# One transformer layer with exact split products on eight cores: high parts first, new schedules, four granules of the last group turned by DMA, and weight loads issued by ScalarE

## The diff under test

- Every product is issued in parts. TensorE first does all high-by-high products of a job, waiting only for the high parts, then those with the low weights, then those with the low data. Before, the three products stood together and waited for all parts.
- The high part of the last group's W_O goes to `wk_s` and that group's z to `qT`, instead of `wo_s` and `zT`. The jobs "za" and "oa", which began the last group's z and output products, are gone; the output product of groups 2 and 3 is one job per 128 rows.
- Granules 0 to 3 of the last group are turned by flips and waves (16 more DMAs) instead of jobs ("t", 0 to 2, 3), which were 10 TensorE transposes.
- The 12 weight loads of groups 1 to 3 are issued from ScalarE's list, not SyncE's.
- The reciprocals of the row sums are transposed by VectorE and stored with four DMAs per group instead of one, so that the sharing product reads them in plain order. Bias, gamma and beta are loaded by one DMA.
- All five lists are in a new order, and the warm matmuls go from 106 to 71. The loads of x and of the first weights are reordered, and the rows and the low parts of the start are dealt out to other engines.

```diff
 TENSOR = (
-    ("warm", 54), ("x", 4), ("warm", 28, 1), ("q", 0, 0), ("q", 1, 0), ("x", 2), ("warm", 8, 2), ("qk", 0, 0),
-    ("warm", 8, 3), ("qk", 1, 0), ("x", 0), ("qk", 3, 0), ("qk", 2, 0), ("x", 1), ("x", 3), ("warm", 8, 4), ("s", 0, 0), ...
+    ("warm", 60), ("x", 4), ("warm", 11, 1), ("x", 1), ("q", 1, 0), ("q", 0, 0), ("x", 0), ("qk", 3, 0),
+    ("qk", 2, 0), ("qk", 1, 0), ("qk", 0, 0), ("x", 2), ("x", 3), ("s", 2, 0), ("s", 6, 0), ("s", 7, 0), ("s", 4, 0),
...
-    ("t", 8, 3), ("t", 7, 3), ("z", 0, 2), ("t", 0, 3), ("u", 1, 0, 3), ("t", 1, 3), ("t", 2, 3), ("u", 1, 1, 3),
-    ("u", 0, 1, 3), ("u", 0, 0, 3), ("o", 2), ("za",), ("z", 0, 3), ("z", 1, 3), ("bw",), ("oa",), ("o", 0, 3),
-    ("o", 1, 3), ("xf", 0), ("xf", 1), ("ff", 0), ("ff", 1),
+    ("z", 1, 2), ("z", 0, 2), ("t", 7, 3), ("t", 6, 3), ("t", 8, 3), ("u", 0, 1, 3), ("u", 1, 1, 3), ("u", 0, 0, 3),
+    ("u", 1, 0, 3), ("o", 0, 2), ("z", 0, 3), ("z", 1, 3), ("o", 1, 2), ("o", 1, 3), ("o", 0, 3), ("bw",), ("xf", 1),
+    ("xf", 0), ("ff", 1), ("ff", 0),
 )
 SYNC = (
...
-    ("load", "v", 1), ("wave", 1, 0, 0), ("wave", 1, 2, 0), ("wave", 1, 1, 0), ("load", "q", 3), ("wave", 1, 3, 0),
-    ("invout", 0), ("load", "o", 1), ("invin", 0), ("load", "k", 3), ("wave", 0, 3, 1), ("wave", 0, 2, 1),
+    ("load", "o", 0), ("wave", 1, 1, 0), ("wave", 1, 3, 0), ("wave", 1, 2, 0), ("wave", 1, 0, 0), ("small",),
+    ("invout", 0), ("wave", 0, 3, 1), ("wave", 0, 1, 1), ("wave", 0, 0, 1), ("wave", 0, 2, 1), ("invin", 0),
...
+        def load_weights(engine, which, G):
+            if G > 0:
+                wait_split(engine, which, G - 1)
+            engine.dma_start(RAW[which][:, :, :], SRC[which][G]).then_inc(w_in[which], 16)
+
+        def parts_of(which, G):
+            return wk_s if (which, G) == ("o", LAST) else PARTS[which]
...
             def scores_of(g, G):
...
+                for kd in range(KD):
+                    if n % GRAN == 0:
+                        pe.wait_ge(jhi_ready, max(split_no["qk", k, G] for k in (kd, KD + kd)) + 1)
+                    part(HIGH, kd, first=kd == 0)
                 if n % GRAN == 0:
                     pe.wait_ge(job_taken, max(job["qk", k, G] for k in range(4)) + 1)
                 if G == 0:
                     pe.wait_ge(job_taken, max(job["x", p] for p in range(g // 2 + 1)) + 1)
...
                 for kd in range(KD):
-                    for c0, c1 in pieces:
-                        mm = split_product(scores[:, n % 2, c0:c1], ...)
+                    mm = part(LOW_WEIGHT + LOW_DATA, kd, last=kd == KD - 1)
                 mm.then_inc(scores_ready, 1)
```

More of the change, by code:

```diff
@@ L37 @@
 TENSOR = (
[14 rows of a table removed]
[14 rows of a table added]
 )
 SCALAR = (
[L54 to L68, removed]
@@ L69 @@
-    ("high", "v", 2), ("exp", 5, 3), ("exp", 0, 3), ("u", 0, 1, 2), ("exp", 6, 3), ("table", "sqrt"), ("exp", 7, 3),
[3 rows of a table removed]
-    ("u", 0, 0, 3), ("high", "o", 3), ("zhi", 0, 3), ("zhi", 1, 3), ("std", 5), ("rows", 5), ("std", 6), ("xf", 0),
-    ("xf", 1),
+    ("std", 4), ("rows", 4), ("std", 1), ("high", "q", 0, 1), ("high", "q", 0, 0), ("x", 4), ("x", 1), ("std", 0),
+    ("q", 1, 0), ("load", "q", 1), ("high", "k", 0, 1), ("high", "k", 0, 0), ("q", 0, 0), ("std", 2), ("x", 0),
+    ("rows", 2), ("load", "k", 1), ("std", 3), ("qk", 3, 0), ("qk", 2, 0), ("qk", 1, 0), ("qk", 0, 0), ("x", 2),
@@ new lines @@
+    ("x", 3), ("table", "exp"), ("exp", 2, 0), ("high", "q", 1), ("high", "v", 0), ("exp", 6, 0), ("high", "k", 1),
+    ("load", "q", 2), ("exp", 7, 0), ("load", "v", 1), ("q", 0, 1), ("exp", 4, 0), ("load", "k", 2), ("exp", 0, 0),
+    ("q", 1, 1), ("high", "q", 2), ("exp", 1, 0), ("t", 1, 0), ("exp", 5, 0), ("load", "q", 3), ("qk", 3, 1),
+    ("exp", 3, 0), ("qk", 0, 1), ("qk", 2, 1), ("qk", 1, 1), ("high", "k", 2), ("q", 1, 2), ("t", 2, 0), ("q", 0, 2),
+    ("t", 0, 0), ("high", "q", 3), ("exp", 3, 1), ("hip", 1, 1, 0), ("u", 0, 1, 0), ("exp", 2, 1), ("exp", 0, 1),
@@ new lines @@
+    ("hip", 1, 3, 0), ("u", 0, 0, 0), ("load", "k", 3), ("hip", 1, 2, 0), ("load", "o", 1), ("exp", 1, 1),
+    ("hip", 1, 0, 0), ("exp", 5, 1), ("exp", 7, 1), ("exp", 4, 1), ("u", 1, 1, 0), ("hip", 0, 0, 1),
+    ("hip", 0, 1, 1), ("exp", 6, 1), ("u", 1, 0, 0), ("qk", 1, 2), ("qk", 0, 2), ("qk", 3, 2), ("qk", 2, 2),
+    ("high", "k", 3), ("zhi", 1, 0), ("exp", 1, 2), ("high", "v", 1), ("hip", 1, 2, 1), ("zhi", 0, 0), ("exp", 3, 2),
+    ("hip", 1, 3, 1), ("load", "v", 2), ("hip", 1, 0, 1), ("high", "o", 1), ("exp", 5, 2), ("u", 0, 1, 1),
@@ new lines @@
+    ("hip", 1, 1, 1), ("exp", 4, 2), ("q", 0, 3), ("exp", 2, 2), ("q", 1, 3), ("exp", 0, 2), ("load", "o", 2),
+    ("exp", 6, 2), ("u", 0, 0, 1), ("qk", 2, 3), ("exp", 7, 2), ("qk", 1, 3), ("hip", 0, 1, 2), ("u", 1, 0, 1),
+    ("hip", 0, 0, 2), ("u", 1, 1, 1), ("qk", 3, 3), ("qk", 0, 3), ("zhi", 0, 1), ("exp", 3, 3), ("high", "v", 2),
+    ("hip", 1, 0, 2), ("zhi", 1, 1), ("exp", 2, 3), ("exp", 0, 3), ("hip", 1, 1, 2), ("load", "v", 3),
+    ("u", 0, 0, 2), ("u", 0, 1, 2), ("hip", 1, 3, 2), ("hip", 1, 2, 2), ("exp", 7, 3), ("exp", 1, 3),
@@ L75 @@
+    ("high", "o", 2), ("u", 1, 1, 2), ("exp", 4, 3), ("hip", 0, 0, 3), ("load", "o", 3), ("u", 1, 0, 2),
+    ("hip", 0, 1, 3), ("t", 9, 3), ("exp", 5, 3), ("t", 3, 3), ("high", "o", 3), ("t", 4, 3), ("t", 5, 3),
+    ("exp", 6, 3), ("table", "sqrt"), ("t", 7, 3), ("t", 6, 3), ("t", 8, 3), ("high", "v", 3), ("zhi", 1, 2),
+    ("zhi", 0, 2), ("u", 0, 1, 3), ("u", 1, 1, 3), ("u", 0, 0, 3), ("u", 1, 0, 3), ("zhi", 0, 3), ("zhi", 1, 3),
+    ("std", 6), ("std", 5), ("xf", 1), ("xf", 0),
 )
 VECTOR = (
-    ("stat", 4), ("rstd", 4), ("stat", 2), ("x", 4), ("rstd", 2), ("stat", 0), ("stat", 3), ("rstd", 0), ("q", 0, 0),
@@ L98 @@
+    ("zlo", 0, 1), ("z", 1, 1), ("flip", 3, 3), ("wsum",), ("max", 2, 3), ("max", 0, 3), ("flip", 2, 3),
+    ("flip", 0, 3), ("u", 0, 0, 2), ("u", 0, 1, 2), ("max", 7, 3), ("max", 1, 3), ("flip", 1, 3), ("o", 1),
[3 rows of a table added]
+    ("zlo", 1, 3), ("o", 1, 2), ("o", 1, 3), ("stat", 6), ("o", 0, 3), ("rstd", 6), ("stat", 5), ("rows", 6),
+    ("rstd", 5), ("rows", 5), ("bw",), ("xf", 1), ("xf", 0), ("ff", 1), ("ff", 0),
 )
 GPSIMD = (
-    ("clear", 1), ("low", "q", 0, 0), ("low", "q", 0, 1), ("xn", 2), ("rows", 3), ("low", "k", 0, 1), ("rows", 1),
@@ L101 @@
[L101 to L104, removed]
-    ("lop", 0, 0, 2), ("lop", 0, 1, 2), ("low", "o", 1), ("lop", 1, 0, 2), ("lop", 1, 3, 2), ("lop", 1, 2, 2),
@@ L106 @@
-    ("lop", 1, 1, 2), ("zlo", 0, 1), ("low", "v", 2), ("low", "o", 2), ("zlo", 1, 2), ("low", "v", 3),
-    ("low", "o", 3), ("bias", 0), ("bias", 1),
+    ("clear", 1), ("low", "q", 0, 1), ("low", "q", 0, 0), ("rows", 0), ("low", "k", 0, 1), ("low", "k", 0, 0),
+    ("xnh", 1), ("rows", 3), ("xn", 1), ("xnh", 2), ("xnh", 0), ("xn", 2), ("low", "q", 1), ("low", "v", 0),
+    ("low", "k", 1), ("xnh", 3), ("xn", 3), ("low", "q", 2), ("split", "o", 0), ("xn", 0), ("low", "k", 2),
+    ("clear", 0), ("low", "q", 3), ("lop", 1, 1, 0), ("lop", 1, 3, 0), ("lop", 1, 2, 0), ("lop", 1, 0, 0), ("beta",),
@@ L142, in attention_ffn @@
     SECOND = KT + OT
-    JOBS = [i for i in TENSOR if i[0] not in ("s", "warm", "za", "oa")]
+    JOBS = [i for i in TENSOR if i[0] not in ("s", "warm")]
     job = {item: n for n, item in enumerate(JOBS)}
@@ L287, in wait_weights @@
             engine.wait_ge(w_in[which], 16 * (G + 1))
-            if G > 0:
+            if (which, G) == ("o", LAST):
+                engine.wait_ge(job_done, max(job["qk", k, LAST] for k in range(4)) + 1)
+            elif G > 0:
                 engine.wait_ge(job_done, 1 + max(n for i, n in job.items() if i[0] == READER[which] and i[-1] == G - 1))
@@ L301, in wait_split, with wait_high @@
                 engine.wait_ge(w_ready[which], whole_no[which, G] + 1)
+        def load_weights(engine, which, G):
[4 more added lines that the diff above has]
+            return wk_s if (which, G) == ("o", LAST) else PARTS[which]
+        def wait_high(engine, which, G, pair=None):
+            if G == 0 and which in HALVED:
+                engine.wait_ge(w_hi, max(weight_no[which, G, half] for half in (range(2) if pair is None else (pair,))))
+            elif (which, G) in BY_POOL:
+                engine.wait_ge(pool_hi, 1 + BY_POOL.index((which, G)))
+            else:
+                engine.wait_ge(w_hi, weight_no[which, G])
         def weight_part(ap, which, pair):
@@ L430, in _ @@
                     sp.wait_ge(inv_ready, G + 1)
-                    sp.dma_start(inv_rows[G].rearrange("(p g) -> p g", p=P), inv[:, G, :]).then_inc(inv_out, 16)
+                    for h in range(HEADS):
+                        sp.dma_start(inv_rows[G, h * TOK:(h + 1) * TOK].rearrange("(g i) -> g i", g=GRAN),
+                                     inv_T[h * Q:h * Q + GRAN, G, :]).then_inc(inv_out, 16)
                 elif kind == "invin":
                     G = item[1]
-                    sp.wait_ge(inv_out, 16 * (G + 1))
```

(199 more changed lines are left out.)

167 lines of the change are left out of this document (76 added, 91 removed), and 29 rows, old and new, of tables (SCALAR, TENSOR, VECTOR).

## The computation

```python
def reference(x, W_Q, W_K, W_V, W_O, weight, bias, gamma, beta):
    n = layernorm(x)                                   # no gamma, eps 1e-5
    q = einsum('bsd,hed->bhse', n, W_Q)                # k and v likewise
    s = where(causal, -1e9, einsum('bhse,bhme->bhsm', q, k) / sqrt(128))
    z = einsum('bhsm,bhme->bhse', softmax(s), v)
    x = x + einsum('bhse,hde->bsd', z, W_O)
    w_q = clip(round(weight / (mean(abs(weight)) + 1e-5)), -1, 1)
    return x + einsum('bsi,oi->bso', layernorm(layernorm(x)) * gamma + beta, w_q) + bias
```

## Baseline

| what | value |
|---|---|
| time, median of 3 runs | 202.53 us (188.13 to 203.27) |
| the profiled execution's own time | 189.94 us |
| its span on the slowest core (core 3) | 188.2 us |
| spans of all cores | 184.4 to 188.2 us |
| PE busy | 173.5 us, 92%, 1150 matmuls |
| VectorE, ScalarE, GpSimd busy | 110.0, 105.2, 103.8 us |
| granted clock, median of die 0 and die 1 | 0.984, 0.983 |

### Its profile

One profiled execution on the slowest core, in us unless ns is written; L12 is line 12 of the kernel. 1 busy time (PEld: TensorE's weight loads), 2 busy tenths in 40 slices (PEclk: granted clock), 3 DMA queues, 4 the chain that ended last, 5 costly groups with the idle time before them and its releaser, 6 DMA issues.

```text
span 188.2 us, 3129 instructions; the slowest of 8 cores (184.4 to 188.2 us)
## 1 busy us (share of the span) xinstructions
PE 173.5 (92%) x1150; PEld 158.4 (84%) x1150; DVE 110.0 (58%) x220; ACT 105.2 (56%) x191; POOL 103.8 (55%) x72
## 2 busy tenths in 40 slices
PE   6988899999994999999999999999999999999643
PEld 6987689999883888998898899978889998899622
DVE  0399937997545065865794454753216397323773
ACT  3677882788448132799651457793814664232540
POOL 5379999975919500299799356999300245002230
PEclk9999999999997999999999999999999999999996
DMA  4895231877863314588303538980300033000001
GB/s 91 278 303 190 104 54 53 309 179 173 196 135 111 111 38 105 125 200 206 109 9 115 129 93 196 212 239 31 111 0 0 3 112 111 0 3 0 0 0 56
DMA packets 9679, 21.13 MB, mean 112 GB/s; under 512 B 2624, under 2 KB 4416, under 8 KB 9664
## 3 DMA queue, kind: packets, MB, share of 16 engines
q1 hardware_dynamic: 9664, 20.93, 41.4%
HBM read 12.26 MB, written 0.28 MB: 67 GB/s over the span
## 4 chain that ended last, share of the span: by engine, by line
PE 45%; DVE 17%; SPq 16%; DMA 9%; ACT 5%; issue 4%; POOL 3%; ACTq 0%
PE ring L588 28%; PE scores L588 14%; SPq L425 14%; DMA pT<-turn 5%; DMA keys_raw<-in_keys 4%; DVE turn L874 3%; DVE scores L863 2%; DVE stats L890 2%; ACT pT L786 2%; PE ring L635 2%; DVE qk L920 1%; POOL wo_s L489 1%; POOL pT L482 1%; ACT turn L778 1%; DVE shift L904 1%
## 5 line engine op out<-in xcount | busy, mean ns | idle before, releaser
L588 PE MATMUL ring<-pT,xn 128*128 128x512 f32 (+3 forms) x288 | 55.7, 349 | 2.7 <-POOL pT L482 2.7
L588 PEld LDWEIGHTS ring<-pT,xn 128*128 128x128 f32 x288 | 49.0, 192 | 9.4 <-issue 2.8
L588 PE MATMUL scores<-xT,qk 128*128 128x512 f32 (+3 forms) x288 | 55.8, 345 | 0.6 <-ACT turn L778 0.5
L482 POOL TENSOR_TENSOR pT<-pT 128x1024 fp32r<-128x1024 f32 x16 | 38.2, 2399 | 29.7 <-ACT pT L786 29.7
L588 PEld LDWEIGHTS scores<-xT,qk 128*128 128x128 f32 x288 | 46.2, 189 | 6.1 <-ACT turn L778 1.0
L778 ACT ACTIVATE turn<-scores,negmax 128x128 f32<-128x128 f32 (+7 forms) x32 | 23.7, 740 | 21.4 <-DVE negmax L863 21.2
L863 DVE CUSTOM_DVE_ANT_0 scores<-scores,mask 128x128 f32<-128x128 f32 (+7 forms) x32 | 24.3, 761 | 18.1 <-PE scores L588 18.0
L920 DVE TENSOR_TENSOR uT<-ring,uT 128x512 fp32r<-128x512 f32 x16 | 10.9, 684 | 24.5 <-ACT uT L841 24.5
L489 POOL TENSOR_TENSOR wo_s<-wo_raw,wo_s 128x1024 fp32r<-128x1024 f32 x3 | 7.2, 2407 | 30.7 <-ACT wo_s L792 30.7
L841 ACT ACTIVATE uT<-ring 128x512 fp32r<-128x512 f32 x16 | 9.5, 595 | 25.3 <-PE ring L588 25.3
L874 DVE STREAM_TRANSPOSE turn<-turn 128x768 f32<-128x768 f32 (+7 forms) x20 | 16.6, 829 | 10.3 <-ACT turn L778 10.2
(11 more groups left out here) (93 smaller groups left out, 211.9 us busy)
## 6 DMA issues: line engine op xcount, KB each, us to landing
pT<-turn SPq DMA_DIRECT2D x48, 128.0 KB, 2.3
wq_raw<-in_wq SPq DMA_DIRECT2D x4, 512.0 KB, 7.8
wk_raw<-in_wk SPq DMA_DIRECT2D x4, 512.0 KB, 6.0
wv_raw<-in_wv SPq DMA_DIRECT2D x4, 512.0 KB, 4.2
wo_raw<-in_wo SPq DMA_DIRECT2D x4, 512.0 KB, 5.5
keys_raw<-inv_rows SPq DMA_DIRECT2D x4, 512.0 KB, 3.8
pT<-turn SPq DMA_DIRECT2D x32, 64.0 KB, 2.0
keys_raw<-in_keys SPq DMA_DIRECT2D x4, 256.0 KB, 7.9
```

What stands on the lines that cost most here:

```text
L482: pool.tensor_tensor(chunk(half, LO, c), f32(chunk(half, LO, c)), f32(chunk(half, HI, c)), ALU.subtract).then_inc(plo_ready, 1)
L588: mm = pe.matmul(dst, stationary(a), moving(m), start=(first and i == 0), stop=(last and i == len(PASSES) - 1), skip_group_check=True)
```

## A guess before measuring

TensorE was taken as the bound, busy 173.5 of 188.2 us. Gains of 3.5 + 1.1 + 1.5 + 1.8 + 0.5 = 8.4 us, from about 189 us, gave 180.5 us, range 176 to 188 us.

## On the chip

The edit saved 4.1% of the run time.

| | before | after |
|---|---|---|
| time, undisturbed runs | 188.13, 190.13 us | 181.02, 181.47, 181.66 us |
| ratio of those, 95% interval | | 0.959 (0.946 to 0.972) |
| all runs | 188.13 to 203.27, median 196.33 us | 181.02 to 196.13, median 181.56 us |
| profiled execution: time, span of the slowest core | 189.94, 188.2 us | 181.02, 179.2 us |
| spans of the eight cores | 184.4 to 188.2 us | 176.4 to 179.2 us |

The change is faster by 4.1%. Three of the eight runs (202.53, 203.27 and 196.13 us) are disturbed ones, in which some cores' clock is lower, and are left out of the ratio; so the median of before is no measure of the kernel.

A forecast was written before the change was run, and what follows sets the result against it.

The forecast's parts named there:

- The hole between 50 and 60 us: Middle: TensorE waits for half 1's first waves, issued between weight loads; loads on ScalarE, issued earlier, win 3.5 us.
- High parts first: Start: scores stop waiting for low parts of qk, about 1.5 us; end: final products likewise, 0.5 us.
- That hole as the measure of the middle: Between 50 and 80 us: 2.7 us idle, 0.7 + 1.0 us lost to the clock; 3.5 of 4.4 us won.
- Ten transposes: Last group: ten TensorE transposes go, 1.1 us; the 16 new waves hide behind some 25 us of other products.
- The last W_O split off the end: End: the new home lets the last W_O split run early, 1.8 us.
- ScalarE waiting inside its loads, ahead of exponentials, the way to 195 us: Twelve loads wait for GpSimd's low parts; if half reaches TensorE, 14 us more; slower by over 2% had chance 0.06.

The follow-up runs named there:

- full waits: Changed kernel, same order and lists, but every job waits for its high and low parts before its first product: 192.21 and 193.62 us, ratio to before 1.020.

## Review

### Why the prediction came near, and where it was wrong

The prediction was 180.5 us, counted down from about 189 us, and the changed kernel took 181.0 to 181.7 us, a ratio of 0.959 (0.946 to 0.972) to before. That it came so near was luck, since errors in the terms cancelled: 4.6 us had been counted for the middle and 2.3 us for the end, and they fell by 3.1 and 3.7 us. The cause given for the largest term was wrong.

The main cause of the outcome is a pair. The first half of it is late waits: TensorE no longer waits for the low part of an operand before it begins a job. The second half is the rest of the change, with all five lists in an order laid for that. With the whole change but full waits the kernel took 192.2 us at best, 2.0% slower than before (0.7 to 3.3%). With the old lists and late waits in the q, qk, scores and pT products it took 186.9 to 188.4 us, 1.1% faster. With both it is 4.1% faster. In the changed kernel a pT product of the third group starts at 128.1 us, with GpSimd's low parts ready at 131.3, and runs through, because 16 of its 24 matmuls don't read them; with full waits it starts at 136.1, and on seven of eight cores the granted clock of that stretch falls to 0.83 to 0.91. The new order was not run apart from the new buffers, the ten transposes fewer and the moved loads.

Step by step:

- **The hole between 50 and 60 us, 3.5 us, by weight loads on ScalarE: wrong.** This is the step that failed. The prediction had SyncE's weight loads hold up the 16 DMAs that move the probabilities of one half (the waves), and with them TensorE. With the loads moved alone in the old kernel the time stayed (189.5 us beside 188.5 to 190.5). With the loads put back on SyncE in the changed one it fell, from 181.0 to 181.7 us to 178.7. On the slowest core the load stood in the issue of the waves for 1.26 us (0.56 to 0.58 us on six others), and without it those issues took 10.5 instead of 11.2 us. What filled the hole was work that doesn't need the low part: two more score tiles ahead of the waiting product, which alone took 0.7% off the old kernel, and late waits, which also closed it. One part of the step was right, that the loads' traffic delays waves. In the changed kernel the load goes out ahead of them, and ScalarE's wait for the last one (0.92 to 2.25 us before) is gone; but GpSimd's low parts, for which TensorE had waited, ended no sooner (56.7 to 58.5 us, before 55.6 to 58.9). With the loads moved alone the hole was gone as well, and TensorE waited up to 1.44 us for an exponential just ahead of it. I read a gap in SyncE's column as the cause because it stood on the chain of waits; the chain showed where the time was, not that another engine would be quicker. The Trainium skill, page "DMA: Bandwidth & Descriptors", section "Issuing engines are not separate DMA queues", has it that transfers issued from different engines run on the same 16 DMA engines and interleave, and that only issue time is saved. The traces agree: beside a 512 KB load issued by ScalarE the last wave took 5.16 us to land, and an exponential waited 2.03 us for it.
- **High parts first, 1.5 us at the start and 0.5 us at the end: the mechanism right, the size wrong.** The start gave 1.7 us, and with full waits it was 21.6 us again, as before (21.4). Full waits cost 1.3 us at the end. But I gave the same waiting rule nothing in the middle, where full waits cost 8.2 us in the new lists.
- **That hole as the measure of the middle: too narrow.** 4.4 us of idle time and clock were read from the slowest core of one execution. Its hole was 2.67 us, the median core's 0.5, and 1.7 of the 4.4 us was a lower clock that no other core had there. On the median core the middle was 144.9 us against 147.2 on that one, and it fell by 3.1 us, where hole and transposes together had been put at 4.6.
- **Ten transposes, 1.1 us: the count right, the time not run alone.** TensorE did 36 instead of 46; four take 0.46 us. ScalarE waited for one of the 16 new waves (0.68 us on the slowest core), TensorE for none.
- **The last W_O split off the end, 1.8 us: near.** With the last group's W_O parts and z put back in the buffers of the other groups the end was 1.4 us longer. The whole end shrank by 3.7 us, where 2.3 had been counted; about 1 us of the rest is the final layer norm, which had been put at nothing: TensorE's two waits for its rows fell from 1.93 and 0.55 us to 1.11 and 0.27 us.
- **ScalarE waiting inside its loads, ahead of exponentials, the way to 195 us: didn't happen**, but a weak form did: an exponential came up to 2.69 us late, through a wave that shared the DMA engines with a load rather than through the waits in ScalarE's list.

### What to carry to other kernels

When an operand comes in parts, begin with the products that need only the first, and then lay out the other lists anew: here the first alone gave 1.1%, the second without the first cost 2.0%, and both gave 4.1%. Before moving DMA issues to another engine, compare the issue times with and without the one suspected (10.5 us for 16 issues without the load and 11.2 with it, here) and look at which transfer the moved one will meet. Cut all cores' timelines at fixed marks before pricing a hole; the slowest core of one execution had a hole of 2.67 us here, the median core one of 0.5.

### What the runs showed of the hardware

- With full waits, TensorE waits of 2.3 to 4.6 us stood in the stretch from 120 to 140 us, whose granted clock was 0.83 to 0.91 on seven cores, against 1.00 on all eight in the changed kernel. On the eighth core it stayed at 1.00 with a wait of 3.22 us. In the kernel before, one core fell to 0.93 around a wait of 2.67 us, and a core with a wait of 1.41 us stayed at 1.00.
- In the changed kernel, with 71 warm matmuls instead of 106, one of eight cores had a granted clock of 0.50 from 12 to 15 us, behind waits of 1.08 and 0.57 us; the others stayed at 1.00. It was at the lower of the two levels, 1.2 GHz. Its first scores came 1.2 us later than the median's, but those of a core at 1.00 came 1.1 us later too. With full waits one core had 0.65 there behind waits of 0.68 and 1.78 us, while another with a wait of 2.53 us stayed at 1.00. The runs don't show what decides it.
- A 512 KB load among the first 16 waves was followed by a wait of ScalarE for a wave: up to 2.25 us in the kernel before (load on SyncE), up to 3.62 us with only the loads moved to ScalarE. In the changed kernel, where the load went out ahead of these waves, there was none.
- The cores of one kernel, equal in work, differed by 2.8 us in span (176.4 to 179.2), and by 0.8 us (176.1 to 176.9) with its loads issued by SyncE, behind the waves.
